# Adjacency windows without zero products, and the last head's diagonals slot by slot

### What is the reference?

```python
# first layer, aggregate
Z = xn @ W
msg = Z[edge_src] * edge_vals[:, None]
agg = relu(segment_sum(msg, edge_dst, 1250))

# second layer, feed-forward: 8 heads, top 8 of 65536 rows for each node and head
w_d = w_down[indices]                      # (1250, 8, 8, 512)
w_u = w_up[indices]
inner = einsum('bd,bhkd->bhk', x, w_d)
vals = relu(inner) * softmax(scores, axis=-1)
out = einsum('bhk,bhkd->bd', vals, w_u)
x = x + out
```

### What was edited?

The opening products are gone; the first edge block of a window (`o == 0`) carries `start=True` on the first slice of each bank. The three closing products become one, of a single column, in the third bank. For the last head of the last node tile, VectorE forms each slot's value as soon as its inner product is there, and ScalarE waits for each value alone.

```diff
@@ ScalarE, up_diagonals
+                    final = t == T - 1 and h == PH - 1
                     act.wait_ge(s_vals, t * PH + (h + 1))
                     for g in range(TK * h, TK * h + TK):
+                        if final:
+                            act.wait_ge(s_vals, t * PH + (h + 1) + (g - TK * h))
                         act.wait_ge(s_slot, t * GPT + (g + 1 + SLOTS - 4))
                         act.activation(diag[g % 4], ident[:, :], ACT.Copy, scale=vals[:, g:g + 1]).then_inc(s_dg, 1)
@@ VectorE, down_products
+                    final = t == T - 1 and h == PH - 1
                     for g in range(TK * h, TK * h + TK):
...
                                                       accum_out=inner[:, g:g + 1])
-                    link(last)
-                    v.scalar_tensor_tensor(vals[:, TK * h:TK * h + TK], inner[:, TK * h:TK * h + TK], 0.0,
-                                           soft[k][:, TK * h:TK * h + TK], ALU.max, ALU.mult).then_inc(s_vals, 1)
+                        if final:
+                            link(last)
+                            v.scalar_tensor_tensor(vals[:, g:g + 1], inner[:, g:g + 1], 0.0, soft[k][:, g:g + 1],
+                                                   ALU.max, ALU.mult).then_inc(s_vals, 1)
+                    if not final:
+                        link(last)
+                        v.scalar_tensor_tensor(vals[:, TK * h:TK * h + TK], inner[:, TK * h:TK * h + TK], 0.0,
+                                               soft[k][:, TK * h:TK * h + TK], ALU.max, ALU.mult).then_inc(s_vals, 1)
@@ TensorE, window_sum
                 pe.wait_ge(s_wevac, w + 1)
                 pe.wait_ge(s_stf, w + 1)
-                for b3 in range(3):
-                    mm(bank(3 * k + b3, P), zero_b, zero_b, start=True, stop=False, skip_group_check=True)
 
                 def edge_products(o):
                     for s in range(T):
                         last = mm(PS[:, 1536 * k + P * s:1536 * k + P * s + P], ohs[o][:, P * s:P * s + P],
-                                  ohd[o], start=False, stop=False, skip_group_check=True)
+                                  ohd[o], start=o == 0 and s % 4 == 0, stop=False, skip_group_check=True)
                     return last
...
-                for b3 in range(3):
-                    last = mm(bank(3 * k + b3, P), zero_b, zero_b, start=False, stop=True, skip_group_check=True)
-                last.then_inc(s_win, 1)
+                mm(bank(3 * k + 2, 1), zero_b, zero_b[:, 0:1], start=False, stop=True,
+                   skip_group_check=True).then_inc(s_win, 1)
```

### What did one profiled run look like?

The page is one execution under the profiler, slowest core; times in us unless marked ns, Lnnn a source line. Parts: engine busy times, 40 slices in busy tenths (PEclk is TensorE's granted clock), DMA queues, the critical chain, the costliest instruction groups (busy, mean ns, idle before and its releaser), DMA issues.

```text
span 1953.0 us, 28424 instructions
## 1 busy us (share of the span) xinstructions
PE 1709.9 (88%) x8675; PEld 932.4 (48%) x8675; DVE 1271.1 (65%) x3337; ACT 413.2 (21%) x992; POOL 931.3 (48%) x1130
## 2 busy tenths in 40 slices
PE   5979999999789997899998789889787988988787
PEld 3428777877343443444445434434343443434332
DVE  4439888887465213811243598887879788887854
ACT  2100000000210120200122134333333333333222
POOL 1007666665301252000000477777777777777773
PEclk8979999999786898999999899999999999989889
DMA  4000000000402474200001789999999999999996
GB/s 153 0 0 2 2 2 2 2 2 2 141 1 81 131 166 97 86 0 0 0 0 66 258 345 401 409 410 409 410 410 409 409 405 408 396 398 403 408 394 256
DMA packets 118862, 384.42 MB, mean 197 GB/s; under 512 B 14188, under 2 KB 19692, under 8 KB 118746
## 3 DMA queue, kind: packets, MB, share of 16 engines
q0 software_dynamic: 97536, 348.17, 46.9%
q1 hardware_dynamic: 21210, 34.70, 5.1%
HBM read 368.73 MB, written 14.09 MB: 196 GB/s over the span
## 4 chain that ended last, share of the span: by engine, by line
PE 54%; DMA 12%; DVE 11%; POOL 8%; issue 6%; ACT 2%; DVEq 0%; POOLq 0%; SPq 0%; ACTq 0%
PE PS L1509 12%; PE PS L1796 9%; DMA ARENA<-in_L_ffn_w_dram,WREG 8%; POOL ARENA L678 6%; PE PS L1495 5%; PE PS L1678 4%; DMA XNT<-in_L_ffn_w_dram,WREG 3%; DVE ARENA L1331 3%; PE PS L1769 3%; PE PS L1592 2%; PE PS L1614 2%; PE PS L1625 2%; PE PS L1559 2%; PE PS L1715 2%; PE PS L1666 2%
## 5 line engine op out<-in xcount | busy, mean ns | idle before, releaser
L678 POOL DMA_INDIRECT ARENA<-in_L_ffn_w_dram,WREG x426 | 419.2, 984 | 439.5 <-DVE WREG L1306 291.6
L1796 PE MATMUL PS<-ARENA 128*128 128x512 f32 x852 | 415.1, 638 | 89.1 <-ACT ARENA L824 89.0
L824 ACT ACTIVATE ARENA<-ident,WREG 128x128 f32<-128x128 f32 x640 | 231.2, 396 | 526.5 <-DVE WREG L1335 330.3
L598 POOL TENSOR_TENSOR XNT<-WREG,wparts 128x128 bf16 x400 | 217.8, 567 | 251.0 <-issue 141.8
L1331 DVE CUSTOM_DVE_ANT_0 ARENA<-ARENA 128x512 f32<-128x512 f32 x426 | 278.5, 689 | 82.2 <-DMA ARENA<-in_L_ffn_w_dram,WREG 81.5
L1796 PEld LDWEIGHTS PS<-ARENA 128*128 128x128 f32 x852 | 170.1, 205 | 311.4 <-issue 169.7
L1509 PEld LDWEIGHTS PS<-XNT,WREG 128*128 128x128 bf16 x2800 | 164.0, 98 | 36.0 <-issue 32.8
L1012 DVE TENSOR_SCALAR WREG<-iota,edgef,windows 128x1280 bf16<-128x1280 int16 x280 | 167.8, 654 | 16.5 <-PE PS L1509 16.3
L1509 PE MATMUL PS<-XNT,WREG 128*128 128x128 bf16 x2800 | 173.9, 219 | 0.0
L1796 PE MATMUL PS<-XNT,ARENA 128*128 128x512 f32 x212 | 110.6, 647 | 41.4 <-ACT ARENA L824 41.4
L678 POOL DMA_INDIRECT XNT<-in_L_ffn_w_dram,WREG x106 | 104.1, 982 | 41.9 <-issue 29.6
(11 more groups left out here) (350 smaller groups left out, 2241.1 us busy)
## 6 DMA issues: line engine op xcount, KB each, us to landing
ARENA<-in_L_ffn_w_dram,WREG POOLq DMA_INDIRECT x426, 12.8
ARENA<-in_L_ffn_W_dram SPq DMA_DIRECT2D x12, 512.0 KB, 5.0
WREG<-in_L_mix_w_qkv_T_dram SPq DMA_DIRECT2D x1, 3072.0 KB, 10.6
X<-in_x_dram SPq DMA_DIRECT2D x1, 2560.0 KB, 10.7
norm_rows<-XN SPq DMA_DIRECT2D x10, 256.0 KB, 3.3
stream_rows<-X SPq DMA_DIRECT2D x10, 256.0 KB, 2.1
X<-stream_rows SPq DMA_DIRECT2D x10, 256.0 KB, 4.4
out_dram<-X SPq DMA_DIRECT2D x9, 256.0 KB
```

Source lines behind the costliest of these rows:

```text
L598: return pool.tensor_tensor(ohd[o].rearrange("p (q c) -> p q c", q=4), eq32[:, ds(b * WIN, WIN)].unsqueeze(1).to_broadcast([P, 4, WIN]), w ...
L678: pool.indirect_dma_start(slot[n % SLOTS], None, d["L1_ffn_w"], bass.IndirectOffsetOnAxis(ap=rowid[k][:, g:g + 1], axis=0)).then_inc(s_gat ...
L824: act.activation(diag[g % 4], ident[:, :], ACT.Copy, scale=vals[:, g:g + 1]).then_inc(s_dg, 1)
L1796: last = mm(bank(6 + k), diag[g % 4], slot[(t * GPT + g) % SLOTS][:, D:2 * D], start=g == 0, stop=g == GPT - 1)
```

### How long did it take before?

| | |
|---|---|
| median of 3 runs | 1960.64 us (1956.14 to 1962.68) |
| profiled execution | 1954.73 us |
| its span | 1953.0 us |
| TensorE (PE) busy | 1709.9 us, 88% |
| VectorE (DVE) busy | 1271.1 us, 65% |
| GpSimd (POOL) busy | 931.3 us, 48% |
| ScalarE (ACT) busy | 413.2 us, 21% |
| edge products (L1509), share of the chain that ended last | 12% |
| products of the gathered rows (L1796), share of the same chain | 9% |

### What was expected?

The prediction took TensorE's own issue of products to set the adjacency stage. It summed 8.5 us there and 2.9 us in the tail to 11.4 us off 1960.6 us, so 1949.2 us, range 1943 to 1956 us.

### Faster or slower?

The kernel needs nearly the same time, 0.25% less.

| | before | after |
|---|---|---|
| median of 14 runs each | 1960.89 us (1956.01 to 1965.37) | 1955.16 us (1951.26 to 1959.75) |
| ratio, with its 95% interval | | 0.9975 (0.9964 to 0.9986) |
| span of the profiled execution | 1953.0 us | 1953.4 us |
| edge products, from the first to the last window's closing | 147.86 to 484.86: 337.0 us | 147.66 to 482.33: 334.7 us |
| last inner product's start to the final addition's start | 1941.07 to 1949.62: 8.55 us | 1944.54 to 1949.96: 5.42 us |

The kernel is 5.7 us faster by the medians, half of the 11.4 us that were forecast, and 4.9 us by the ratio (2.7 to 7.1 us). The two profiled executions are equally long all the same: between 593 and 656 us, in a stage that the change doesn't touch, the granted clock (a mix there of the 1.2 and 2.4 GHz levels) was lower after, and the same 278 products took 4 us more.

The account below looks back on a forecast made before the run.

Parts of the forecast that it names:

- the adjacency windows: Adjacency stage, 40 windows: removed openings and closings save 9 us, less about 1 us perhaps lost to VectorE; 8.5 us summed.
- 0.23 us a window: 9 us: Adjacency stage: five 0.057 us products removed give 0.28 us a window, taken as 0.23 us; 9 us over 40 windows.
- waits no longer hidden: First edge product of a window: its waits on VectorE and GpSimd, formerly hidden behind openings, reduce 0.28 to 0.23 us.
- "issue" gap of 0.23 us: Between closing and opening products: a short gap in which TensorE waits for nothing shown.
- the gap between windows absorbs the savings: Adjacency stage rival: the gap absorbs the savings and VectorE paces, only the tail counts; about 1957.7 us, no separate chance.
- VectorE pacing: First 35 us: VectorE has only 0.15 us of idle time, so about 1 us of the gain may be lost.
- The tail: Last head of the last node tile: forming values slot by slot removes TensorE's idle time, 2.9 us.
- the seven slots formed early: Last head: slots formed ahead save nothing, as TensorE is busy with the previous head's sixteen passes until 1939.56 us.
- VectorE's extra operations: Last head: VectorE's extra single-column work fits in its 0.54 us of idle time per slot.
- The price of a product: Adjacency stage: each 128-column closing product takes 0.057 us; five a window make 11.3 us over 40 windows.
- The clock, named as the way to slower: Adjacency stage: denser TensorE stream brings clock 0.92, 340 us grow by 27 us, about 1976 us; chance of slower 0.02.

Follow-up runs that it names:

- the adjacency part alone: The kernel before with only the openings removed and one single-column closing product, the last head as before: 1959.19 us, ratio 0.9995 to the kernel before.
- the tail alone: The kernel before with only the last head's values and diagonals formed slot by slot, openings and closings as before: 1956.56 us, ratio 0.9985 to the kernel before.

### Why was the prediction half right?

**The forecast was 1949.2 us, 11.4 us off 1960.6 us; measured were 1955.16 against 1960.89 us, 5.7 us off.** The direction was right and the size twice too large. By the ratio it is 4.9 us (2.7 to 7.1 us). The error is in one term, that of the adjacency windows: 8.5 us in the sum, 2.3 us in the stage.

**The main cause: between two windows TensorE's instruction queue sets the pace, not the products.** Before each window the queue loads the window's word (0.30 us) and computes two bounds from it, then passes its waits. From that load to the window's first edge product there are 1.40 us at the least before and 1.34 us after. The load begins 0.67 us ahead of the last edge product's start at most boundaries, with three closing products behind that or one. The six zero products ran beside this work. Removing five and shrinking the sixth cut TensorE's busy time in the stage by 13.3 us and raised its idle time by 11.0 us; the stage went from 337.0 to 334.7 us. The proof: with the load and the arithmetic moved in between the edge blocks the gap from the closing to the next edge product fell from 0.60 to 0.77 us down to 0.03 us, the stage to 312.9 us and the time to 1932.29 us. With the same move and the zero products kept the stage took 323.6 us.

In the trace the load, the arithmetic and the branch stand in the queue's rows, and no product behind them starts until they are done: at one boundary of the kernel before, the last arithmetic ends 1.11 us after the load began and the first opening product starts at 1.27 us. The Trainium skill, "Perfetto Trace Analysis", section "Sequencer Loop", tells the two kinds apart: the sequencer pushes an engine instruction into a queue, while it starts executing a control instruction in microcode. The trace agrees in that the array's products ran on while the load and the arithmetic were executed.

**The step that failed: "0.23 us a window: 9 us".** The prediction took 0.28 us of products off each window and gave back 0.05 us for waits no longer hidden. It saw the "issue" gap of 0.23 us in the chain of waits and treated it as a constant that stands beside the products. It is a remainder: the queue's work less what the products cover of it. Take products away and it grows: at the same boundary TensorE idled 0.21 us before and 0.54 us after. Measured: 2.3 us between the stage's two profiles, 0.06 us a window, and with the adjacency part alone a ratio of 0.9995 (0.9982 to 1.0008), where 9 us would be 0.9954. By parts: with a single closing product and the openings kept the stage took 337.1 us, so the two closings were worth nothing; the openings give what there is, as the first edge product now comes 0.06 us sooner after the load (at the least, 0.04 us in the median). The account is not exact: with the closings doubled to six the stage took 339.3 us, where a queue that sets the pace alone would have left it at 337.0 us.

**The prediction had named this rival**, that the gap between windows absorbs the savings, with 1957.7 us, but gave it too little weight. What it says of VectorE pacing is only true of the first windows: the gaps ahead of the fifth and sixth window are 1.40 and 1.20 us after, against 0.77 and 1.18 us before, 0.65 us lost where 1 us was forecast. With the tail alone, where the adjacency stage is as before, the two gaps were 1.10 and 1.15 us, so part of the 0.65 us is the difference of one execution from another. VectorE doesn't pace the others: with the queue's work moved out of the gap, the gaps were 0.03 us from the seventh window on.

**The tail was right.** The prediction refused to count the seven slots formed early and took only the 2.89 us in which TensorE idled before the last head, because the head before still keeps it busy. With the tail alone the kernel took 1956.56 us against 1958.96 us, 2.4 us less by the medians and 2.9 us by the ratio of 0.9985 (1.0 to 4.9 us); in the profiles the end comes 3.1 us sooner after the last inner product. The slots of the last head arrive every 1.23 to 1.28 us in the kernel before, and not every 1.23 us; no term of the sum hangs on it. VectorE's extra operations, one for each slot's value, did fit between the arriving slots: its idle time before an inner product fell from 0.54 to 0.35 us, and did not vanish.

**The price of a product was right**, 0.056 us: with the load and the arithmetic moved out of the gap, the stage took 323.6 us with the six zero products and 312.9 us with one of a single column, 10.7 us for what was reckoned at 11.3 us.

**The clock, named as the way to slower, did nothing in the stage**: 0.99 of full speed over it before and after. Right behind the stage it took back most of the stage's gain in this profile. There TensorE idles 2.5 us and then does the twenty last products of the aggregate: 8.82 us before, at the 2.4 GHz level throughout, and 10.52 us after, where the granted clock was at the 1.2 GHz level for 3.4 us, from 485.9 us on. From the stage's first product to the addition behind those twenty it is 348.8 us before and 348.0 us after: 0.8 us are left of 2.3 us. The adjacency part alone has 10.52 us too, the tail alone 8.82 us, and both kernels with the queue's work moved 8.82 us; but the openings kept with one closing have 10.32 us, and doubled closings 10.52 us. There is one profile of each, and what decides it is not shown.

### What carries over to other kernels?

Where the chain of waits says "issue" in front of a repeated group, look at the engine's queue rows before counting work removed beside it: register loads, arithmetic on them, branches and waits are a second chain, and the time is the longer of the two. Here taking products out of the gap gave 2.3 us of the stage, and moving the register work to where products were queued gave 21.8 us. An idle gap that is a remainder grows by what is taken out next to it, so judge a saving by which of the two chains is the longer afterwards, and not by busy time.

### What did the runs show that was not expected?

- A wait that is an instruction of its own (EVENT_SEMAPHORE) takes TensorE's queue 51 ns, and 0.105 to 0.125 us from its start to the next one's, even when what it waits for was done long before. The Trainium skill, "Perfetto Trace Analysis", section "Identifying Dependency Chains", says that instructions which wait on several engines may have such instructions inserted ahead of them; the trace has 320 of them at the edge products' waits of the 40 windows, eight a window, one for each early block. They cost nothing where enough products are already queued for the array: with the load and the arithmetic moved away, the gap was 0.03 us with all 320 in place.
- Three more closing products delayed the load by 0.08 us a boundary, and two fewer did not speed it up (the load 0.158 us behind the branch with three closings and with one). Why it isn't even was not tried.
- The granted clock moved a stage that no edit touches by 4 us between two profiled executions (0.67 and 0.61 of full speed over 59 and 63 us), nearly as much as the 5.7 us of the whole change.
